# Score maxima packed two to a PSUM bank, and the last normalisation moved from GpSimd to VectorE

### Which function is being tuned?

```python
def _L0_attn_ref(x, Wq, Wk, Wv, Wo):
    q = (x @ Wq.T).reshape(b, t, H, DH).transpose(0, 2, 1, 3)
    ...
    q = q * cos + _rotate_half(q) * sin
    k = k * cos + _rotate_half(k) * sin
    qg = q.reshape(b, HKV, G, t, DH)
    scores = jnp.einsum('bhgtd,bhkd->bhgtk', qg.astype(jnp.float32), k.astype(jnp.float32)) / math.sqrt(DH)
    causal = jnp.tril(jnp.ones((t, t), dtype=bool))
    scores = jnp.where(causal[None, None, None], scores, jnp.finfo(jnp.float32).min)
    attn = jax.nn.softmax(scores, axis=-1).astype(x.dtype)
    ctx = jnp.einsum('bhgtk,bhkd->bhgtd', attn, v)
    out = ctx.reshape(b, H, t, DH).transpose(0, 2, 1, 3).reshape(b, t, E)
    return out @ Wo.T

x = x + 0.5 * _L0_ffn_ref(_layernorm(x, axis=-1), ...)
x = x + _L0_attn_ref(_layernorm(x, axis=-1), ...)
x = x + 0.5 * _L0_ffn_ref(_layernorm(x, axis=-1), ...)
```

### What does the change do?

Within a head the spans are put in a new order, and the short ones are paired: tiles 0 and 2 (128 and 384 keys), 1 and 5 (256 and 256), 4 and 6 (128 and 384) lie side by side in one bank. Nine banks are taken for a head where it was twelve, outside group 0, whose 48 spans keep a bank each. TensorE waits for a free bank only ahead of the first span of a pair; VectorE waits until both spans of a pair are written before it reduces the first, and the bank is free once both are reduced. The number of products and reduces, and their sizes, stay. The four normalisations of the last tokens go from GpSimd, which ran them among the masks of group 0, to VectorE, and the transposes and products that use them stand some places earlier in the order of group 0.

```diff
@@ -334,11 +334,6 @@
         self.nc.vector.tensor_scalar(self.tokens(t, j), self.tokens(t, j), self.moments[:, j, 0:1],
                                      self.rstd[:, j:j + 1], ALU.subtract, ALU.mult).then_inc(self.x_norm, 1)
 
-    def scale_on_pool(self, pool, t, j):
-        pool.wait_ge(self.rstd_done, t + 1)
-        self.nc.gpsimd.tensor_scalar(self.tokens(t, j), self.tokens(t, j), self.moments[:, j, 0:1],
-                                     self.rstd[:, j:j + 1], ALU.subtract, ALU.mult).then_inc(self.x_norm, 1)
-
     def transpose(self, pe, t, j, bank):
         pe.wait_ge(self.x_norm, TILES * t + j + 1)
         for k in range(DK):
@@ -591,13 +586,20 @@
     QC = E // P
 
     def __init__(self):
-        self.spans = []
-        for n in range(self.RMAX):
-            hh, qt = divmod(n, QT)
-            if P * qt >= BANK:
-                self.spans.append((self.RMAX + HPG * hh + qt - QT // 2, hh, qt, 0, BANK))
-            k0 = P * qt // BANK * BANK
-            self.spans.append((n, hh, qt, k0, P * qt + P - k0))
+        self.spans, self.offset, self.first_of, self.last_of = [], [], [], []
+        for hh in range(HPG):
+            for together in ((0, 2), (-4,), (1, 5), (-5,), (3,), (-6,), (4, 6), (-7,), (7,)):
+                offset = 0
+                for i, qt in enumerate(together):
+                    if qt < 0:
+                        self.spans.append((self.RMAX + HPG * hh - qt - QT // 2, hh, -qt, 0, BANK))
+                    else:
+                        k0 = P * qt // BANK * BANK
+                        self.spans.append((QT * hh + qt, hh, qt, k0, P * qt + P - k0))
+                    self.offset.append(offset)
+                    self.first_of.append(i == 0)
+                    self.last_of.append(i == len(together) - 1)
+                    offset += self.spans[-1][4]
         self.NS = len(self.spans)
         self.HALF = self.NS // 2
         units = [(kt, P * kt, BANK - P * kt) for kt in range(BANK // P)]
@@ -652,8 +654,9 @@
 
         QC = self.QC
         if g == 0:
-            return [(at, ("x1", j, 0)) for j, at in enumerate((13, 15, 18, 20))] + \
-                   [(at, ("product", QC + 1, k)) for k, at in enumerate((26, 29, 32, 35))]
+            return [(at, ("scale", j, 0)) for j, at in enumerate((7, 8, 9, 10))] + \
+                   [(at, ("x1", j, 0)) for j, at in enumerate((11, 13, 15, 17))] + \
+                   [(at, ("product", QC + 1, k)) for k, at in enumerate((22, 25, 28, 31))]
         if g > QC + 1:
             return []
         c, shift = g - 1, 4 if g == 1 else 0
@@ -665,6 +668,7 @@
 
         free = [(-self.SRING + n, self.SM + n) for n in range(self.SRING)]
         released = self.NS
+        self.number = {(0, n): n for n in range(self.NS)}
         self.sm, self.after, held = {}, {}, {}
 
         def take(use):
@@ -681,8 +685,16 @@
         for g, items in enumerate(self.orders):
             for what, a, b in items:
                 if what == "row_max" and g + a < NKV:
-                    take(("span", g + a, b))
-                    give(("span", g + a, b))
+                    if self.first_of[b]:
+                        take(("span", g + a, b))
+                    else:
+                        self.sm["span", g + a, b] = self.sm["span", g + a, b - 1][0], None
+                        held["span", g + a, b] = held.pop(("span", g + a, b - 1))
+                    self.number[g + a, b] = released
+                    if self.last_of[b]:
+                        give(("span", g + a, b))
+                    else:
+                        released += 1
                 elif what in ("x1", "wo"):
                     take((what, a))
                     give((what, a))
@@ -785,27 +797,36 @@
     def key_rows(self, dve, slot):
         self.nc.vector.memset(self.k[slot][SROWS:P, :], -1.0).then_inc(self.key_rows_ready, 1)
 
+    def columns(self, g, n):
+
+        first, keys = self.plan.offset[n] if g else 0, self.plan.spans[n][4]
+        return slice(first, first + keys)
+
     def row_max(self, pe, g, n, bank):
 
         _, hh, qt, k0, keys = self.plan.spans[n]
         self.wait_loaded(pe, g, n)
-        self.nc.tensor.matmul(self.psum[:, bank, 0:keys], self.q[g % SLOTS][0:SROWS, hh, P * qt:P * qt + P],
+        self.nc.tensor.matmul(self.psum[:, bank, self.columns(g, n)], self.q[g % SLOTS][0:SROWS, hh, P * qt:P * qt + P],
                               self.k[g % SLOTS][0:SROWS, k0:k0 + keys], start=True, stop=True).then_inc(self.sm_ps, 1)
 
     def reduce(self, dve, g, n, bank):
 
         plan = self.plan
         column, _, _, k0, keys = plan.spans[n]
-        scores, to = self.psum[:, bank, 0:keys], self.rowmax[:, column:column + 1]
+        scores, to = self.psum[:, bank, self.columns(g, n)], self.rowmax[:, column:column + 1]
         if n == 0 and g:
             dve.wait_ge(self.m_parts, g)
         if (g, n) == (0, 0):
             dve.wait_ge(self.const_ready, 4)
-        dve.wait_ge(self.sm_ps, plan.NS * g + n + 1)
+        scored = plan.NS * g + n + (1 if plan.last_of[n] or not g else 2)
         if column >= plan.RMAX:
+            dve.wait_ge(self.sm_ps, scored)
             self.nc.vector.tensor_reduce(to, scores, mybir.AxisListType.X, ALU.max).then_inc(self.sm_free, 1)
         else:
+            if plan.number[g, n] >= plan.SRING:
+                dve.wait_ge(self.sm_free, plan.number[g, n] - plan.SRING + 1)
             dve.sem_inc(self.apart, 1)
+            dve.wait_ge(self.sm_ps, scored)
             self.nc.vector.tensor_tensor_reduce(out=self.unused[:, n % plan.SRING, 0:keys], in0=scores,
                                                 in1=self.mask[:, BANK - keys:BANK], scale=1.0, scalar=NEG,
                                                 op0=ALU.add, op1=ALU.max, accum_out=to).then_inc(self.sm_free, 1)
@@ -1604,14 +1625,8 @@
 
             def beside(g, u):
 
-                if (g, u) == (0, 2):
+                if (g, u) == (0, 0):
                     norm1.reciprocal_deviation(pool, PROJECTED)
-                    pool.wait_ge(first.stored, 16 * TILES * NGROUP)
-                    norm1.scale_on_pool(pool, PROJECTED, 0)
-                    norm1.scale_on_pool(pool, PROJECTED, 1)
-                if (g, u) == (0, 3):
-                    norm1.scale_on_pool(pool, PROJECTED, 2)
-                    norm1.scale_on_pool(pool, PROJECTED, 3)
                 if 0 < g <= QC + 1 and u == QT:
                     heads.add_sine(pool, PROJECTED, g - 1)
                     heads.lower_parts(pool, (QC + 1) * PROJECTED + g - 1)
@@ -1645,6 +1660,8 @@
             def bank_of(use):
 
                 bank, releases = plan.sm[use]
+                if releases is None:
+                    return bank
                 if releases > 0:
                     pe.wait_ge(sm_free, releases)
                 else:
@@ -1937,6 +1954,9 @@
                         maxima.reduce(dve, g + a, b, plan.sm["span", g + a, b][0])
                         if b == NS - 1:
                             maxima.cut(dve, g + a, plan.after["span", g + a, b])
+                    elif what == "scale":
+                        dve.wait_ge(first.stored, 16 * TILES * NGROUP)
+                        norm1.scale(dve, PROJECTED, a)
                     elif what == "x1":
                         norm1.cut_low(dve, PROJECTED, a, plan.sm["x1", a][0])
                         dve.wait_ge(norm1.low_done, TILES * PROJECTED + a + 1)
```

### What did one profiled run look like?

The page is one execution under the profiler, slowest core; times in us unless marked ns, Lnnn a source line. Parts: engine busy times, 40 slices in busy tenths (PEclk is TensorE's granted clock), DMA queues, the critical chain, the costliest instruction groups (busy, mean ns, idle before and its releaser), DMA issues.

```text
span 1412.7 us, 19570 instructions
## 1 busy us (share of the span) xinstructions
PE 1353.4 (96%) x7017; PEld 868.0 (61%) x7017; DVE 756.5 (54%) x1950; ACT 527.7 (37%) x992; POOL 294.8 (21%) x319
## 2 busy tenths in 40 slices
PE   4999999999999979999999999999999999999999
PEld 3788888888886633333333333334678888888887
DVE  5443544434447577788888888884442232321212
ACT  3322221222122134666677777776311111111111
POOL 1111142133133131233312111211102111121111
PEclk9999999999999989999999999999999999999999
DMA  5211113334006111432233452353680020110100
GB/s 178 85 45 63 60 31 108 138 144 127 30 18 156 20 37 20 64 63 51 50 52 50 66 151 41 50 127 122 182 295 28 0 90 0 45 46 1 60 1 30
DMA packets 95649, 103.29 MB, mean 73 GB/s; under 512 B 50640, under 2 KB 58832, under 8 KB 94784
## 3 DMA queue, kind: packets, MB, share of 16 engines
q1 hardware_dynamic: 92112, 101.68, 26.8%
q10 hardware_dynamic: 3440, 0.36, 0.2%
HBM read 67.08 MB, written 34.41 MB: 72 GB/s over the span
## 4 chain that ended last, share of the span: by engine, by line
PE 88%; DVE 5%; issue 3%; DMA 1%; ACT 1%; ACTq 1%; POOL 1%; SPq 1%; DVEq 0%; POOLq 0%
PE psum L1811 17%; PE psum L1159 17%; PE psum L1695 9%; PE psum L792 9%; PE psum L1135 9%; PE psum L1785 8%; PE psum L1674 8%; PE psum L468 3%; PE psum L1410 2%; PE psum L345 1%; PE psum L480 1%; DVE masked_scores L809 1%; PE psum L254 1%; DVE rowmax L806 1%; DMA recip_sb<-recips 1%
## 5 line engine op out<-in xcount | busy, mean ns | idle before, releaser
L1844 ACT ACTIVATE probs<-psum 128x512 f32<-128x512 f32 (+1 forms) x608 | 315.0, 579 | 148.2 <-PE psum L1674 143.1
L809 DVE CUSTOM_DVE_ANT_0 masked_scores<-psum,mask 128x128 bf16<-128x128 f32 (+3 forms) x512 | 234.3, 485 | 47.9 <-PE psum L792 42.0
L792 PE MATMUL psum<-k_stack,q_stack 96*128 96x512 bf16 (+3 forms) x768 | 230.2, 333 | 20.3 <-DVE rowmax L809 17.1
L1674 PE MATMUL psum<-q_stack,k_stack 98*128 98x512 bf16 (+1 forms) x608 | 219.4, 375 | 0.3 <-ACT probs L1844 0.3
L806 DVE TENSOR_REDUCE rowmax<-psum 128x1 f32<-128x512 f32 x256 | 176.0, 688 | 24.6 <-PE psum L792 22.9
L1695 PE MATMUL psum<-probs,v_ones 128*32 128x512 f32 (+3 forms) x1536 | 164.7, 501 | 4.6 <-POOL probs L1630 4.6
L792 PEld LDWEIGHTS psum<-k_stack,q_stack 96*128 96x128 bf16 x768 | 71.8, 98 | 155.7 <-DVE rowmax L809 90.6
L1630 POOL TENSOR_SCALAR_AFFINE_SELECT probs<-probs 128x512 f32<-128x512 f32 x128 | 81.8, 639 | 346.3 <-ACT probs L1844 322.6
L2013 DVE SCALAR_TENSOR_TENSOR ffn_hid<-ffn_hid,psum 128x512 f32<-128x512 f32 (+1 forms) x44 | 30.2, 686 | 187.5 <-ACT ffn_hid L1878 187.5
L1636 POOL TENSOR_TENSOR ffn_hidL<-ffn_hid,ffn_hidH 128x512 fp32r<-128x512 f32 (+1 forms) x44 | 56.8, 1292 | 344.4 <-ACT ffn_hidH L1884 344.4
L1674 PEld LDWEIGHTS psum<-q_stack,k_stack 98*128 98x128 bf16 x608 | 57.7, 98 | 96.1 <-ACT probs L1844 68.5
(11 more groups left out here) (158 smaller groups left out, 2583.3 us busy)
## 6 DMA issues: line engine op xcount, KB each, us to landing
q_stack<-q_parts SPq DMA_DIRECT2D x90, 128.0 KB, 4.5
q_parts<-parts SPq DMA_DIRECT2D x48, 128.0 KB, 1.8
ffn_x<-L_attn_x SPq DMA_DIRECT2D x4, 1024.0 KB, 6.2
ffn_res<-L_attn_x SPq DMA_DIRECT2D x4, 1024.0 KB, 8.2
x<-ffn_res SPq DMA_DIRECT2D x16, 256.0 KB, 2.1
context<-ctx_out SPq DMA_DIRECT2D x64, 64.0 KB, 2.4
o_res<-x SPq DMA_DIRECT2D x4, 1024.0 KB, 8.6
ctx_sb<-context SPq DMA_DIRECT2D x16, 256.0 KB, 7.3
```

The costliest lines, as they stand in the source:

```text
L792: self.nc.tensor.matmul(self.psum[:, bank, 0:keys], self.q[g % SLOTS][0:SROWS, hh, P * qt:P * qt + P], self.k[g % SLOTS][0:SROWS, k0:k0 + ...
L809: self.nc.vector.tensor_tensor_reduce(out=self.unused[:, n % plan.SRING, 0:keys], in0=scores, in1=self.mask[:, BANK - keys:BANK], scale=1. ...
L1674: nc.tensor.matmul(st_tile(g, n), k[slot][0:MROWS, P * kt:P * kt + P], q[slot][0:MROWS, hh:hh + together, q0:q0 + w], start=True, stop=Tru ...
L1844: nc.scalar.activation(probs_tile(g, u)[:, hh:hh + together, 0:units[u][2]], st_tile(g, a), ACT.Exp, scale=DH ** -0.5).then_inc(st_free, 1)
```

### How fast was the old version?

| what | value |
|---|---|
| time, median of 3 (lowest, highest) | 1413.64 us (1410.55, 1413.99) |
| profiled execution: its time, its span | 1414.45 us, 1412.7 us |
| busy: PE, DVE, ACT, POOL | 1353.4, 756.5, 527.7, 294.8 us |
| L792 `row_max` products | x768, 230.2 us |
| L809 masked reduces; L806 full reduces | x512, 234.3 us; x256, 176.0 us |
| L1844 exponentials | x608, 315.0 us |
| L1630 masks on POOL | x128, 81.8 us |

### What happened to the run time?

The edit saved 1.8% of the run time.

The changed kernel takes 1388.05 us (median of 4 runs, 1387.60 to 1388.67) against 1413.40 us for the kernel before in the same comparison: 25.4 us less, a ratio of 0.9821 with a 95% interval of 0.9806 to 0.9835. The profiled execution took 1388.67 us and its span is 1386.7 us.

What follows compares the result with a forecast made beforehand. The prediction took the attention stage to be bound by TensorE and VectorE waiting for each other in turn over four banks with too little slack. Its sum was 1413.6 - 12 - 3 = 1398.6 us, forecast 1399 us, range 1386 to 1413 us.

Steps and rivals of the forecast that it cites:

- Mutual waiting on too little slack: Attention stage, about 500 to 970 us: TensorE stands 70.8 us for banks, VectorE's masked reduces 32.9 us for spans.
- The pairs and the order bring 12 us: From 560 to 960 us: a third more slack recovers about a quarter of VectorE's about 50 us idle time, 12 us.
- the second term: Two pairs of normalisations moved from GpSimd to VectorE: about 3 us net saved.
- The source of the slack: Four banks between TensorE and VectorE: pairing fills each with 512 columns, before 384 on average, a third more reduce work.
- The normalisations bring 3 us: Normalisations leave GpSimd: TensorE's 3.53 us stand and 0.51 clock addressed, VectorE takes on 2.8 us; about 3 us net saved.
- The strongest way to the other side: 180 pairs outside group 0 hold VectorE 0.1 us each, under 5 us returned: about 1424 us; slower by over 0.3%: 0.13.

### Why was the prediction right in direction and short in size?

Between two loads of finished maxima the kernel works through one group of four heads; the groups are the first one, which holds the moved normalisations, then five in which a projection holds one of the four banks for part of the time, and then, but for two, late ones in which only the score maxima use the ring.

**The main cause.** Through the pairs of short spans in one bank, and through an order that spreads the short spans, the ring of four PSUM banks between TensorE and VectorE holds more reduce work ahead of VectorE. With both, and with the wait for a span, treated below, put back to its old place, the fourteen groups behind the first take 396.43 us in place of 414.88, 18.5 us less, out of the 25.4 us that the kernel gained; the normalisations moved to VectorE, with the earlier places of the work that uses them, bring another 5.2 us in the first group. That it is the ring is shown by taking a bank away: with three banks for the maxima and all else as changed the kernel took 1412.6 us (a single run), though the number of hand-overs stayed as low as in the change.

**Mutual waiting on too little slack, not a lack of engine time: right.** Over equal work, thirteen groups, the time fell from 379.19 to 363.02 us, the weight loads of TensorE's span products waited 23.0 us for VectorE's banks in place of 71.3, and VectorE's idle time fell from 49.5 to 35.7 us, with the reduces unchanged in number and mean duration. The prediction took such waits of weight loads, 70.8 us, for stands of the products. The products themselves were idle for 11.65 us of the 379.19 and for 2.00 of the 363.02.

**The pairs and the order bring 12 us: the term that was too small.** It was a quarter of some 50 us of idle time of VectorE from 560 to 960 us. In the 13 groups of about that stretch 13.8 of 49.5 us of idle time went, 28%, so the quarter was near. What the term missed is outside it: VectorE's busy time fell by 2.4 us too, where the prediction let it stay, and the group ahead, of which the stretch took in only the end (it ran from 545.11 to 580.80 us), went from 35.69 to 32.09 us, 3.6 us more: 19.8 us in place of 12. The quarter was an estimate without a run behind it, and part of what it met came from the order of the spans and, 1.3 us, from the place of a wait, neither of which it counted. With the second term short as well, the measured 1388.05 us lie 11 us under the forecast of 1399 us, near the low end of its range.

**The source of the slack: half seen.** The prediction counted average columns per bank, 512 for 384. Runs with a bank for every span show that the order of the spans matters by itself. The least that three banks in a row hold ranks four orders: 512 columns with the short spans together, 28.21 us a late group; 768 in the old order, 27.09; 1024 in the new order and in another even one, 26.77 and 26.67. The pairs then gave 8.5 us more, 6.6 of them in the five groups with a projection, most of which went from 31.05 to 29.92 us; a late group, with all four banks, went only from 26.77 to 26.57. The same pairs are worth more where a bank is missing.

**The normalisations bring 3 us: too small.** The first group fell from 49.72 to 44.18 us, and with the normalisations back on GpSimd, and the transposes and products that use them at their old places, it was 49.39: 5.2 us. Which of the two did it was not measured. The prediction took TensorE's stand of 3.53 us and the low clock behind it, and charged VectorE 2.8 us for its four passes. The stand is gone, and the granted clock behind it is 1.00 in place of 0.51. The passes took 2.6 us together, and VectorE's idle time in the group still fell, from 11.6 to 4.6 us: it had room for them, though what they cost was not measured by itself.

**The strongest way to the other side, a pair that holds VectorE up: at most a small cost.** The prediction feared 0.1 us a pair, since both spans must be written before VectorE starts and both reduced before the bank is free. Three banks with pairs and four banks with a span each, in the same order, hold 1536 columns on average, and took 27.53 and 26.77 us a late group. That is 0.76 us for 12 pairs, 0.06 us a pair, and it includes what a bank less costs in other ways, since three banks also look less far ahead; so it bounds the cost of the coarser parcel there. With the fourth bank the gain covers it. That VectorE must wait for both spans is no choice of this kernel: the Trainium skill, PSUM — Partial Sum Buffer, section "PSUM bank collisions raise a hardware error", says that TensorE and VectorE must not touch one bank at the same time, even at different columns (for the same partitions). No run here shows such a collision, as every kernel keeps them apart.

**Not in the prediction: the place of a wait.** The diff moves VectorE's wait for a span behind the increment of a semaphore. In the kernel before, that alone brought 6.9 us (1406.9 us), since a masked reduce that has to wait starts 0.15 us sooner: 0.42 us after the start of a product of 512 keys in place of 0.57, and by as much for 384 keys (0.37 for 0.53) and 256 keys (0.31 for 0.46), while full reduces, which never had the increment, start after 0.43 us in both kernels. In the changed kernel, taking it out costs about 1 us (1389.1 against 1388.05 us; the ranges of the runs, 1388.37 to 1390.12 and 1387.60 to 1388.67, overlap). So the sum missed a step of the diff, but little of the missing size came from it: 1.3 us of the fourteen groups. The fuller ring and the shorter start act on the same wait, and whichever comes second finds less left. The Trainium skill, Perfetto Trace Analysis, section "Per-engine timelines", bears on it: there an instruction that the sequencer handles alone holds the sequencer while it waits, and the next is decoded only after it, whereas an instruction of VectorE is pushed into a wait queue, decoded beforehand. The 0.57 and 0.42 us from product to reduce agree with that; no run here looks inside the sequencer, so why it is 0.15 us is not shown.

**What stays open.** How the 18.5 us split between pairs and order with the wait in its old place was not measured; the 8.5 us of the pairs and the 4.6 us of the order are of kernels with the wait moved.

### What carries over to other kernels?

Where two engines wait for each other through a few buffers in a fixed order, look at the least work that the buffers hold at any moment, not at the average: spread the small parcels, and pack them where packing doesn't coarsen the hand-over too much. Put a wait on the instruction that needs it, not on a semaphore operation ahead of it. Gains that cure the same wait don't add: measure a part by taking it out of the whole and by putting it alone into the old kernel, as the two can differ by a factor of six (7.9 and 1.3 us here).

### What did the runs show of the hardware that was not expected?

A masked reduce of VectorE started 0.57 us after the start of the product it waits for (128x512) when a semaphore increment of VectorE stood between wait and reduce, and 0.42 us after it when the wait stood on the reduce. The 0.15 us were the same for spans of 384 and 256 keys. The granted clock was down at 0.50 from 505 to 510 us in the changed kernel as in the one before (0.51), behind a stand of TensorE of 2.86 us (2.73 us before), and it came back later, 0.69 against 1.00 from 510 to 515 us; the second fall, at 520 to 525 us, is gone together with the stand of 3.53 us ahead of it.
